# An eight-core adapter and fp8 layer: the branch on a flag moved ahead of the turn of a column of values

**Profile.** How to read it: one execution, slowest core, us unless ns; L and a number is a source line. 1 busy time by engine, 2 the same in 40 slices (tenths; PEclk the granted TensorE clock), 3 DMA queues, 4 the chain that set the end, 5 groups by cost and what they waited for, 6 DMA issues and landing times.

```text
span 252.3 us, 2561 instructions; the slowest of 8 cores (246.3 to 252.3 us)
## 1 busy us (share of the span) xinstructions
PE 222.4 (88%) x990; PEld 172.8 (68%) x990; DVE 149.6 (59%) x204; ACT 107.2 (43%) x100; POOL 33.9 (13%) x19
## 2 busy tenths in 40 slices
PE   0194699999799999999999999999999996997685
PEld 0063488878588788788788777887887874783343
DVE  0000837288878246478879898624151733799963
ACT  2444387684563556914905571103131100684110
POOL 0000000010344033124000000000010010009900
PEclk9997599999998889999999999999999999999979
DMA  6999950815799726154153100000002030470044
GB/s 101 281 291 346 270 225 19 255 70 168 179 303 375 312 49 207 79 166 116 51 169 108 58 0 0 3 0 0 0 6 80 1 95 4 133 289 0 0 167 169
DMA packets 10240, 32.44 MB, mean 129 GB/s; under 512 B 1520, under 2 KB 2032, under 8 KB 10224
## 3 DMA queue, kind: packets, MB, share of 16 engines
q1 hardware_dynamic: 9936, 31.11, 39.1%
q0 software_dynamic: 288, 1.11, 1.5%
HBM read 30.12 MB, written 2.10 MB: 128 GB/s over the span
## 4 chain that ended last, share of the span: by engine, by line
PE 75%; DVE 10%; DMA 7%; SPq 4%; issue 2%; ACT 1%; DVEq 0%
PE h_ps L427 40%; PE h_ps L504 12%; DMA w_land<-in_W 7%; PE h_ps L440 5%; PE side L420 4%; PE h_ps L636 3%; DVE q L1053 3%; DVE h_own L1051 2%; PE h_ps L575 1%; DVE tok_max L840 1%; SPq L301 1%; PE side L427 1%; DVE w_lo L857 1%; SPq L305 1%; DVE sq L845 1%
## 5 line engine op out<-in xcount | busy, mean ns | idle before, releaser
L427 PE MATMUL h_ps<-w_hi,x_hi 128*128 128x512 f32 x496 | 125.1, 404 | 14.4 <-ACT w_hi L685 14.4
L427 PEld LDWEIGHTS h_ps<-w_hi,x_hi 128*128 128x128 f32 x496 | 95.8, 194 | 35.4 <-issue 15.5
L840 DVE TENSOR_REDUCE tok_max<-h_ps 128x1 f32<-128x1024 f32 x27 | 32.8, 1222 | 31.8 <-PE h_ps L440 31.7
L667 ACT ACTIVATE x_hi<-x_land_even 128x1024 fp32r<-128x1024 f32 x16 | 16.6, 1056 | 19.8 <-DMA x_land_even<-in_x_t 17.0
L674 ACT ACTIVATE sq<-x_land_odd 128x2048 bf16<-128x2048 f32 x8 | 15.2, 1905 | 21.4 <-DVE sq_sum L846 21.3
L364 POOL TENSOR_TENSOR w_sq_sum<-w_sq_sum,w_sq 128x1152 bf16<-128x1152 bf16 x7 | 17.9, 2563 | 45.8 <-ACT w_sq L680 45.8
L420 PE MATMUL side<-x_hi,a_hi 128*128 128x512 f32 x64 | 19.3, 431 | 3.7 <-ACT a_hi L697 3.7
L674 ACT ACTIVATE sq<-x_land_even 128x2048 bf16<-128x2048 f32 x8 | 15.2, 1906 | 15.4 <-DVE sq_sum L846 15.4
L440 PE MATMUL h_ps<-b_hi,xa_hi 128*128 128x512 f32 x62 | 19.3, 395 | 1.8 <-DVE xa_hi L820 1.8
L504 PE MATMUL h_ps<-w_hi,x_lo 128*128 128x512 f32 x64 | 17.1, 401 | 2.2 <-issue 2.2
L667 ACT ACTIVATE x_hi<-x_land_odd 128x1024 fp32r<-128x1024 f32 x16 | 16.1, 1051 | 5.3 <-DMA x_land_odd<-in_x_t 3.4
(11 more groups left out here) (143 smaller groups left out, 224.0 us busy)
## 6 DMA issues: line engine op xcount, KB each, us to landing
x_land_even<-in_x_t SPq DMA_DIRECT2D x16, 512.0 KB, 6.0
x_land_odd<-in_x_t SPq DMA_DIRECT2D x16, 512.0 KB, 5.2
w_land<-in_W SPq DMA_DIRECT2D x8, 512.0 KB, 16.9
weight_f<-in_weight SPq DMA_DIRECT2D x8, 512.0 KB, 9.6
res<-in_x_rows SPq DMA_DIRECT2D x4, 512.0 KB, 6.0
out<-res SPq DMA_DIRECT2D x7, 256.0 KB, 2.5
a_land<-in_A SPq DMA_DIRECT2D x1, 512.0 KB, 13.9
b_land<-in_B SPq DMA_DIRECT2D x1, 512.0 KB, 19.3
```

Source lines behind the costliest of these rows:

```text
L427: nc.tensor.matmul(ps[:, hs], x_hi[:, c % 2, k, tok(j)], w_hi[:, k, hs], start=k == 0, stop=False)
L667: nc.scalar.activation(x_hi[:, c % 2, 2 * p:2 * p + 2, :], x_land[c % 2][:, 2 * p:2 * p + 2, :], ACT.Copy).then_inc(x_hi_ready, 1)
L840: nc.vector.tensor_reduce(tok_max[:, n:n + 1], h, AX.X, ALU.max, apply_absolute_value=True).then_inc(screened, 1)
```

**Timings so far.**

| | us |
|---|---|
| median of 3 runs | 251.16 (250.46 to 251.59) |
| span of the profiled execution, slowest core (core 5) | 252.3 |
| spans of the 8 cores | 246.3 to 252.3 |
| TensorE busy | 222.4 (88%) |
| VectorE busy | 149.6 (59%) |
| ScalarE busy | 107.2 (43%) |
| TensorE's share of the chain that ended last | 75% |

**Reference program.**

```python
H = einsum('btd,od->bto', x, W)
xa = einsum('btd,brd->btr', x, A[adapter_idx])
h = H + einsum('btr,bor->bto', xa, B[adapter_idx]) * s[adapter_idx]
amax_x, amax_w = max(abs(h)), max(abs(weight))
x_scale = amax_x / (448 * 0.8)
w_scale = maximum(amax_x, amax_w) / (448 * 0.8)
h_dq = fp8(h / x_scale) * x_scale
w_dq = fp8(weight / w_scale) * w_scale
out = x + einsum('bsd,od->bso', h_dq, w_dq) + bias
```

**Change tried.** The branch on the flag moves from behind tile 37 to behind tile 33, ten tiles behind the turn of the second values (tile 23). The wait for the candidates' values and their turn stay behind tile 36, and so now come after the branch in the order of instructions. The number of tiles, waits and other instructions is the same.

```diff
@@ -46,8 +46,8 @@
 
 
 TILES_PER_SEQ = 2 * KT
-MASK_AT, SCREEN_AT, EXACT_XA_AT, SECOND_AT, VALUE_AT, PATH_AT, SPREAD_AT, FIRST_Q_AT, LAST_AT = (
-    10, 19, 20, 23, 36, 37, 39, 54, PER_CHUNK * TILES_PER_SEQ)
+MASK_AT, SCREEN_AT, EXACT_XA_AT, SECOND_AT, PATH_AT, VALUE_AT, SPREAD_AT, FIRST_Q_AT, LAST_AT = (
+    10, 19, 20, 23, 33, 36, 39, 54, PER_CHUNK * TILES_PER_SEQ)
 
 
 TURN_Q = {(0, 0): 1, (0, 1): 2, (1, 1): 3}
@@ -588,10 +588,7 @@
             pe.wait_ge(cand_second_ready, 1)
             pe.wait_ge(peaks_used, 1)
             turn_column(cand_top8[:, 1:2], side[0:1, HALF:HALF + P], cand_second_turned)
-            corr(SECOND_AT, VALUE_AT)
-            pe.wait_ge(cand_value_ready, 1)
-            turn_column(cand_value[:, 0:1], side[0:1, HALF + P:HALF + 2 * P], cand_value_turned)
-            corr(VALUE_AT, PATH_AT)
+            corr(SECOND_AT, PATH_AT)
 
 
             pe.wait_ge(flag_ready, 1)
@@ -605,7 +602,10 @@
                 pe.wait_ge(every_col_ready, 1)
                 turn_column(all_col[:, 0:1], side[0:1, HALF:HALF + P], every_col_turned)
 
-            corr(PATH_AT, SPREAD_AT)
+            corr(PATH_AT, VALUE_AT)
+            pe.wait_ge(cand_value_ready, 1)
+            turn_column(cand_value[:, 0:1], side[0:1, HALF + P:HALF + 2 * P], cand_value_turned)
+            corr(VALUE_AT, SPREAD_AT)
             pe.wait_ge(amax_ready, 1)
             nc.tensor.matmul(side[:, HALF + 2 * P:HALF + 2 * P + 2], ones[0:1, :], amax_row[0:1, :],
                              start=True, stop=True).then_inc(amax_spread, 1)
```

**Outcome.** New time over old: 0.9852, so faster.

| | before | changed |
|---|---|---|
| median, us | 250.99 (250.46 to 251.59, 6 runs) | 247.12 (246.50 to 250.25, 6 runs) |
| ratio | | 0.9852, 95% interval 0.9812 to 0.9891 |
| spans of the 8 cores in the profiled execution, us | 246.3 to 252.3 | 239.5 to 248.1 |
| TensorE busy, slowest core, us | 222.4 | 221.6 |

The change takes 3.87 us off, 1.5%; the interval of the ratio is a gain of 2.7 to 4.7 us. The work is the same; what goes is time without work, and time at half clock behind it.

The account below looks back on a forecast made before the run. The prediction took TensorE as the limit where the change acts, with VectorE waiting for it at the end. The hole's shrinkage gave 251.16 - 1.46 = 249.7 us, rounded up to 249.8 us, range 248.9 to 251.6.

Parts of the forecast that it names:

- What the hole counts from: TensorE's branch on the flag: the sequencer runs ahead, held by the last wait; work resumes 4.79 us after that wait's release.
- That it is a far jump, with code to be fetched: TensorE's branch on the zero flag: a far jump, started at the wait's release, with work resuming 4.79 us later.
- The size of the hole: Idle time behind TensorE's branch on the slowest core: shrinks from 2.19 us to 0.73 us, 1.46 us less.
- The clock behind the hole: TensorE behind the branch: no clock term was given; everything there was to move by the hole's 1.46 us alone.
- That all behind the branch, VectorE's closing part too, moves by the same time: Scale product, quantisation and VectorE's closing part, which waits for TensorE at 227.8 us: all come 1.46 us earlier.
- The rival of no gain, 251.2 us: TensorE's branch: fetch starts when the array nearly reaches it, same 2.19 us hole 2.3 us earlier; within 0.5% had chance 0.42.

**Why the time fell by more than was predicted.**

The main cause of the 3.87 us (250.99 to 247.12 us) is that TensorE's sequencer, which reads the instructions, the flag and the branch on it and jumps over the general path, is held by the last wait ahead of the branch. Before the change that was the wait for the candidates' values, which are ready some 4 us after the flag. After it the flag's own wait is the last one, and the code behind the jump is loaded while ten tiles (pairs of products) are worked off. The hole behind the branch, in which the array has no work and waits for no engine, fell from 1.92 to 2.67 us over the cores to 0.15 to 0.95 us, and with it went a stretch at half clock behind the hole.

- What the hole counts from: right. The prediction said that the sequencer works ahead of the array and that the first product behind the branch comes 4.79 us after the last wait is released. Measured, it came 4.28 to 5.03 us after the values before, and 4.27 to 5.08 us after the flag in the changed kernel. The strongest evidence is a pair of kernels that move the wait and the branch separately. With the branch at tile 33, as in the changed kernel, but the values' wait still ahead of it, the hole was 4.00 to 4.45 us and the kernel took 253.47 us, 1.0% more than before; with the branch left at tile 37, where it was before, and only the values' wait put behind it, the hole was 0.45 us at most and the kernel took 246.91 us.

- That it is a far jump, with code to be fetched: right. With the path that is jumped over written out for one sequence instead of 32, and the order of branch and waits as before, no core showed a hole and the kernel took 246.40 us. The Trainium skill, "Runtime: NRT & Kernel Launch", section "Instruction fetch mechanics", says that a taken branch whose target lies outside what is already loaded stalls until the target's code has been fetched. The runs agree: only the length of the path was changed, and holes of about 2.3 us went away. The traces also record the read of 16 KB of code: it began 1.83 to 2.51 us after the wait that was last ahead of the branch, the values' before and the flag's in the changed kernel, and the first product behind the branch followed 2.4 to 3.2 us later.

- The size of the hole: a little too small. The prediction took 1.46 us from the slowest core, where the hole before was 2.19 us and the rest was forecast at 0.73 us. On that core 0.15 us were left, since the first product came 4.27 us after the flag and not the 4.79 us that were taken over from the values; this time is not a constant. Over the cores the mean hole was 2.3 us before, and 0.5 to 0.6 us in the two profiles of the changed kernel, so about 1.8 us went.

- The clock behind the hole: this is the step that failed. The prediction let everything behind the branch move by the length of the hole alone, so it put what the clock gives back at nothing. In fact the array fell to half clock (1.2 instead of 2.4 GHz) behind such a hole on most cores. The stretch to look at runs from the scale product, which spreads the maximum to all partitions, to the first product of the second stage, the fp8 layer. In the first profile before, cores 0 to 4 and 7 took 13.35 to 14.38 us for it, where 12.34 us is the full-clock time. A second profile of the same kernel showed 13.54 to 13.96 us on seven of eight cores; on one of these the granted clock was 0.68 and 0.75 in the two stretches of 3 us behind the hole, with 0.50 from 208 to 210 us, and sixteen products took 4.75 instead of 3.83 us. On cores 0 and 1 of the first profile part of the loss lies elsewhere: there the granted clock also read 0.81 from 222 to 224 us, long after it had been back at 1.00, so the second profile is the cleaner one. The prediction's rows came from core 5, whose granted clock stayed at 1.00 behind the hole up to 227.8 us (us, busy time and number of PE, PEld, DVE, ACT and POOL, then the granted clock, DMA share, GB/s):

```profile
214.00:227.80 13.80, 13.53 (x65) 10.45 (x65) 10.98 (x19) 9.57 (x9) 0.88 (x1) 1.00 0.55 193
```

So the slowest core of one profile hid a term that most cores paid. The changed kernel takes 12.33 to 12.36 us there on all cores, in two profiles. The whole stretch from the turn of the second values (ten tiles ahead of the branch in the changed kernel) to the second stage took 24.6 and 24.9 us in the mean before and 21.5 us after. It fell by 3.1 to 3.4 us: 1.8 us of hole and, as the rest, 1.3 to 1.6 us of clock. Where the hole was made longer, 4.00 to 4.45 us, the clock fell to half on all eight cores; with the short path and no hole it stayed full on all eight up to the second stage. The Trainium skill, "TensorE: Matmul & The Clock Gate", section "Part 1: The HAM clock gate", says that idleness brings the array down to 1.2 GHz; the rows agree, as the granted clock fell behind idle stretches of 1.9 to 2.8 us on 13 of the 16 cores in the two profiles before.

- That all behind the branch, VectorE's closing part too, moves by the same time: only in part. On the slowest core of the first profiles the second stage's first product came 5.36 us earlier (2.94 us of it ahead of the change, where executions differ anyway, and 2.42 us from the stretch of the branch), but VectorE's last correction only 3.46 us (227.81 to 224.35 us). On that core VectorE no longer waits for TensorE there; the rounding ahead of it ran beside GpSimd's bias additions and took 3.37 us, where it takes 1.22 us when they are not running. From the second stage's first product to the end the mean of the cores was 23.79 and 24.33 us before, 24.33 and 24.59 us after; the two profiles before differ by as much, so whether some tenths of a us are given back is not shown.

- What stays open: the stretch gives 3.1 to 3.4 us, and the slowest core gained 3.87 us. The interval of that gain is 2.7 to 4.7 us, so no gap between the two is shown. The stretch also became more even over the cores (23.02 to 25.25 us before in the second profile, 21.10 to 21.75 us after), which would help a slowest core more than the mean, but that is argued, not shown. The part ahead of the change varied by 1.4 us between two executions of the kernel before, and was 0.9 to 2.5 us shorter in both profiles of the changed kernel; whether the change has a part in that is open too.

- The rival of no gain, 251.2 us: it held that the jump starts only when the array has nearly reached the branch, so that the same hole merely appears earlier. Then the kernels with the branch at tile 33 should show the same hole; it was 4.00 to 4.45 us with the values' wait ahead and 0.95 us at most with it behind. With the branch at tile 37 and the values' wait behind it, 0.45 us at most were left of 1.92 to 2.67 us.

**What to carry to other kernels.**

Put a branch on a value ahead of every wait that comes later than that value, with enough queued work between the value's making and the branch to cover the jump (here 4.7 us; ten product pairs left 0.15 to 0.95 us uncovered, fourteen 0.45 us at most); a wait that costs nothing by itself can still hold the sequencer. A path that is never entered can cost by its length when it is jumped over, so write it short where that is possible: one pass written out in place of 32 gave 246.40 us with the branch left alone, as much as the change did. A loop may do the same, but was not tried. And before a hole on TensorE is priced by its length, look at the granted clock behind it on all cores, not on the slowest alone.

**What the runs showed of the hardware.**

- From the release of the last wait to the first product behind a far jump TensorE took 4.27 to 5.08 us in five profiles (two of the kernel before, two of the changed one, one with the values' wait ahead of the branch at tile 33); with one pass of the general path in place of 32 there was no hole at all. Of this time 1.83 to 2.51 us pass up to the recorded read of 16 KB of code, and 2.42 to 3.15 us from the read's start to the product.
- The sequencer does not go ahead without end. With the branch 14 tiles behind the turn of the second values, the turn of the values on four cores came 6.13 to 6.38 us after the flag instead of 4.7 us. On core 0 that puts the start of the jump at an estimated 205.12 - 4.7 = 200.4 us (4.7 us being the mean of the kernel before and of the changed one), when the array was in its fifth of those 14 tiles: 9 to 10 tiles ahead. The recorded read of code says the same: it came at 202.59 us, 3.60 us after the flag, where 1.83 to 2.51 us are usual, and by the changed kernel's mean of 2.0 us that puts the start at an estimated 200.6 us. The Trainium skill, "Advanced Engine Details and Errata", section "Engine Queue Depths", gives TensorE's queue 64 places; the estimate from the trace is a smaller lead, about 20 products and 20 weight loads for 9 to 10 tiles.
- Behind holes of 1.91 to 2.81 us the granted clock fell to half on 6 of 8 and 7 of 8 cores in the two profiles of the kernel before, behind holes of 4.00 to 4.45 us on all 8. Where the hole was under 1 us or there was none (four profiles), it fell on no core before the second stage.
- VectorE's rounding of 128x1024 (line 1053) took 1.22 or 1.23 us when GpSimd's bias additions had not begun or were over, and 3.25 to 3.46 us when it started while they ran, in the four profiles of the kernel before and of the changed one.
